# Two-hop graph kernel: row pairs of the second hop behind every second row block, eight-row segments at the end, one addition per group's sums

## The edit

- The four segments of four rows become two of eight rows: (104, 112) and (112, 120).
- In the segments behind the first, the seven banks of a group are reduced into `group_sums`, and one addition of 128x896 adds them to `H`.
- `LATE` falls from 34 to 6: only the six pairs of piece 0 are made in segment NS, behind its group 5. The other 56 are made in the second hop's first group, behind row blocks 0, 2, 4 and so on to 110. All 124 row blocks of that group are written out on TensorE without a loop.
- VectorE copies those 56 pairs and not ScalarE. In that group VectorE does for each even row block: the copy of the pair, then the cast of the row block four further on. ScalarE only converts.
- SP's and POOL's programs are the same but for the shorter list of segments.

```
-    SEGS = [[(0, 48), (48, 80), (80, 96), (96, 104), (104, 108), (108, 112), (112, 116), (116, 120), (120, RB)],
+    SEGS = [[(0, 48), (48, 80), (80, 96), (96, 104), (104, 112), (112, 120), (120, RB)],
...
-        LATE = PIECES[5][0] // 2
+        LATE = PIECES[0][1] // 2
+        def late_pair(row):
+            n = LATE + row // 2
+            return n if row % 2 == 0 and n < ROW_PAIRS else None
...  (ScalarE, segment NS)
-                if ig >= 3:
-                    for n in pairs_of(ig - 3):
+                if ig == 5:
+                    for n in pairs_of(0):
                         copy_rows(1, n)
...  (TensorE: the same in segment NS; then, the second hop's first group)
             e.wait_ge(s_rows_in, ROW_PAIRS + LATE)
-            for slot in range(RING * LATE_ROUNDS):
-                n, a = slot // RING, slot % RING
-                hop_block(1, 0, 0, n, a, hop_in[:, slot, :])
-                if LATE <= LATE + slot - LATE_SLOT < ROW_PAIRS:
-                    rows_from_windows(1, LATE + slot - LATE_SLOT)
-            e.wait_ge(s_rows_in, 2 * ROW_PAIRS)
-            hop(1, 0, 0, LATE_ROUNDS, rounds_of(1, 0))
+            for row in range(RB):
+                if row == 2 * (ROW_PAIRS - LATE):
+                    e.wait_ge(s_rows_in, 2 * ROW_PAIRS)
+                hop_block(1, 0, 0, row // RING, row % RING, hop_in[:, row, :])
+                if (n := late_pair(row)) is not None:
+                    rows_from_windows(1, n)
...  (VectorE, segments of the first hop)
-                        if added_banks >= 2:
-                            e.wait_ge(s_added2, added_banks - 1)
-                        taken = take_bank(0, seg, ig, j, added[:, j % 2, :, :])
-                        e.wait_ge(s_taken, taken)
-                        nc.vector.tensor_tensor(node_sums(ig, j), node_sums(ig, j), added[:, j % 2, :, :], ALU.add)\
-                            .then_inc(s_added2, 1)
+                        taken = take_bank(0, seg, ig, j, node_sums(ig, j) if seg == 0 else
+                                          group_sums[:, 2 * j:2 * j + 2, :])
+                    e.wait_ge(s_taken, taken)
+                    if seg > 0:
+                        link(nc.vector.tensor_tensor(H[:, nodes(ig), :], H[:, nodes(ig), :], group_sums[:, :, :], ALU.add))
...  (VectorE, the second hop's first group)
-            convert_counts(1, 0, 0, 0, rounds_of(1, 0))
+            def copy_late(row):
+                if (n := late_pair(row)) is not None:
+                    e.wait_ge(s_wide, ROW_PAIRS + n + 1)
+                    nc.vector.tensor_copy(hop_in[:, 2 * n:2 * n + 2, :].rearrange("p a f -> p (a f)"),
+                                          last_bank[:, 0:6 * D]).then_inc(s_rows_in, 1)
+            def convert_row(row):
+                a, n0 = row % RING, loads_before(1, 0, 0) + row // RING
+                e.wait_ge(s_a[a], (n0 + 1) * 16)
+                e.wait_ge(s_afree[a], n0 + 1)
+                nc.vector.tensor_copy(ring[:, a, :, :], raw[:, a, :, :]).then_inc(s_conv[a], 1)
+            convert_row(0)
+            convert_row(2)
+            for row in range(0, RB, 2):
+                copy_late(row)
+                if row + RING < RB:
+                    convert_row(row + RING)
```

More of the change, by code:

```diff
@@ L240, in gnn_two_layers @@
         assert HOME_FIRST[-1] == RB
-        added = sb("added", [P, 2, 2, D])
         dst_g = OH_all[:, :, :].rearrange("p k e -> p (k e)").bitcast(i32)
@@ L340, in gnn_two_layers @@
         s_taken = sem("banks_taken")
-        s_added2 = sem("banks_added")
         s_rows = [[sem(f"rows_gathered{q}_{s}") for s in range(S)] for q in range(2)]
@@ L434, in pairs_of @@
             return range(PIECES[n][0] // 2, PIECES[n][1] // 2)
-        LATE = PIECES[5][0] // 2
-        LATE_SLOT = 4
-        LATE_ROUNDS = -(-(LATE_SLOT + ROW_PAIRS - LATE) // RING)
+        LATE = PIECES[0][1] // 2
+        def late_pair(row):
+            n = LATE + row // 2
+            return n if row % 2 == 0 and n < ROW_PAIRS else None
         put_to = counts.rearrange("r c -> (r c)").rearrange("(n a) -> n a", a=1)
@@ L901, in copy_rows @@
                                      last_bank[:, 0:6 * D], ACT.Copy).then_inc(s_rows_in, 1)
[L903 to L907, removed]
             for ig in range(IG):
@@ L919, in _ @@
                     store_parts(1, ig - 1)
-                if ig >= 3:
-                    for n in pairs_of(ig - 3):
+                if ig == 5:
+                    for n in pairs_of(0):
                         copy_rows(1, n)
-            for n in pairs_of(4):
-                copy_rows(1, n)
             store_parts(1, IG - 1)
@@ L935, in last_deviation @@
                 nc.scalar.activation(std[:, nodes(ig)], var[:, nodes(ig)], ACT.Sqrt).then_inc(s_dev, 1)
[L937 to L949, removed]
+            convert_counts(1, 0, 0, 0, rounds_of(1, 0))
             for ig in range(1, IG):
@@ L1132, in _ @@
                     close_banks()
-                    if seg == NS and ig >= 3:
-                        for n in pairs_of(ig - 3):
+                    if seg == NS and ig == 5:
+                        for n in pairs_of(0):
                             rows_from_windows(1, n)
-            for n in pairs_of(4):
-                rows_from_windows(1, n)
             def transpose_h2(ig, part):
@@ L1465, in _ @@
             e.wait_ge(s_parts, IG)
-            added_banks = 0
             for seg in range(NS):
@@ L1471, in _ @@
                     for j in range(len(hop_bank)):
-                        if seg == 0:
-                            take_bank(0, seg, ig, j, node_sums(ig, j))
-                            continue
-                        if added_banks >= 2:
-                            e.wait_ge(s_added2, added_banks - 1)
-                        taken = take_bank(0, seg, ig, j, added[:, j % 2, :, :])
-                        e.wait_ge(s_taken, taken)
-                        nc.vector.tensor_tensor(node_sums(ig, j), node_sums(ig, j), added[:, j % 2, :, :], ALU.add)\
-                            .then_inc(s_added2, 1)
-                        added_banks += 1
-            e.wait_ge(s_added2, added_banks)
+                        taken = take_bank(0, seg, ig, j, node_sums(ig, j) if seg == 0 else
[3 more added lines that the diff above has]
+                        link(nc.vector.tensor_tensor(H[:, nodes(ig), :], H[:, nodes(ig), :], group_sums[:, :, :], ALU.add))
             link(nc.vector.tensor_tensor(H[:, :, :], H[:, :, :], U[:, :, :], ALU.add))
```

## The computation

```
x_t  = mlp(x);  e_t = mlp(edge_attr)
msgs = x_t[src] * e_t * dp_scale
out  = x + segment_sum(msgs, dst) * res_w              # then norm, gamma, beta
x1   = layernorm(x + out)

deg  = number of edges with this destination, plus 1   # a loop at each node
w_e  = deg[src]**-0.5 * deg[dst]**-0.5
h    = x1
for hop in range(2):
    h = segment_sum(w_e * h[dst], src)                 # with the loops
out2 = layernorm(x1 + h @ W.T + b)
```

## The kernel as it stood

| | us |
|---|---|
| median of three runs (9919.83 to 9924.2) | 9923.74 |
| the profiled execution: its own time | 9939.66 |
| its span in the trace | 9937.9 |

### Profiler output for the unedited kernel

How to read it: one execution, slowest core, us unless ns; L and a number is a source line. 1 busy time by engine, 2 the same in 40 slices (tenths; PEclk the granted TensorE clock), 3 DMA queues, 4 the chain that set the end, 5 groups by cost and what they waited for, 6 DMA issues and landing times.

```text
span 9937.9 us, 125640 instructions
## 1 busy us (share of the span) xinstructions
PE 5524.2 (56%) x39252; PEld 4364.7 (44%) x39253; DVE 4060.4 (41%) x9268; ACT 2703.4 (27%) x3084; POOL 6327.4 (64%) x6293
## 2 busy tenths in 40 slices
PE   4566655555555666666500000039407687769999
PEld 2444443434434444444300000039307575559998
DVE  3655544444444655555540000014203355535555
ACT  1222222222222222222100000026204342246766
POOL 2777777777777777777787777778777777000000
PEclk9756555555555566655555555569758787779999
DMA  5777411111111111111111000026204342246655
GB/s 169 255 247 248 158 36 35 36 35 35 36 35 35 36 35 34 36 35 34 41 39 42 0 0 0 0 64 174 73 0 132 106 119 70 86 124 183 191 183 168
DMA packets 658793, 836.21 MB, mean 84 GB/s; under 512 B 295468, under 2 KB 521160, under 8 KB 657872
## 3 DMA queue, kind: packets, MB, share of 16 engines
q1 hardware_dynamic: 430816, 721.24, 23.2%
q0 software_dynamic: 200800, 103.24, 5.8%
q10 hardware_dynamic: 27018, 9.90, 0.4%
HBM read 604.47 MB, written 229.32 MB: 84 GB/s over the span
## 4 chain that ended last, share of the span: by engine, by line
POOL 58%; issue 19%; PE 16%; DVE 3%; SPq 2%; DMA 1%; ACT 0%; DVEq 0%; POOLq 0%; ACTq 0%
POOL arena L761 29%; POOL counts L775 29%; PE bank L1088 8%; PE compared L1088 4%; PE sums L1088 2%; DVE added L1451 2%; SPq L656 1%; SPq L657 1%; DMA digits<-H 1%; DVE arena L1446 1%; PE bank L979 0%; PE bank L990 0%; SPq L555 0%; PE bank L987 0%; DVE H L1451 0%
## 5 line engine op out<-in xcount | busy, mean ns | idle before, releaser
L775 POOL DMA_INDIRECT counts<-weight,cell x3125 | 3293.7, 1054 | 953.5 <-issue 953.5
L761 POOL DMA_INDIRECT arena<-node_rows,idx x3125 | 2998.0, 959 | 1090.6 <-issue 952.2
L891 ACT ACTIVATE arena<-arena 128x1792 bf16<-128x1792 uint8 x864 | 1462.8, 1696 | 2957.6 <-DMA arena<-counts 2314.3
L1088 PE MATMUL compared<-arena 128*128 (+1 forms) x6944 | 1191.0, 255 | 1932.0 <-DVE arena L1446 1891.5
L1446 DVE CAST arena<-arena 128x1792 bf16<-128x1792 uint8 x854 | 934.0, 1100 | 2829.9 <-DMA arena<-counts 2278.0
L1088 PE MATMUL bank<-arena 128*128 (+1 forms) x13888 | 1523.5, 256 | 0.0
L1088 PEld LDWEIGHTS compared<-arena 128*128 128x128 bf16 x6944 | 647.5, 101 | 1964.7 <-issue 1870.6
L1088 PEld LDWEIGHTS bank<-arena 128*128 128x128 bf16 x13888 | 1253.2, 102 | 10.7
L857 ACT ACTIVATE H<-bank 128x512 bf16<-128x512 f32 x500 | 253.3, 507 | 3339.6 <-DVE bank L1356 3339.4
L1356 DVE TENSOR_TENSOR bank<-bank,arena 128x512 f32<-128x512 f32 x500 | 293.6, 587 | 1800.0 <-DMA arena<-node_rows,idx 1459.9
L1044 PE MATMUL bank<-b2e,ones_b 3*128 3x512 bf16 x500 | 249.1, 498 | 1072.2 <-DVE H L1366 1072.2
(11 more groups left out here) (223 smaller groups left out, 4908.8 us busy)
## 6 DMA issues: line engine op xcount, KB each, us to landing
arena<-counts SPq DMA_DIRECT2D x1736, 224.0 KB
counts<-X SPq DMA_DIRECT2D x124, 1568.0 KB
arena<-in_edge_attr SPq DMA_DIRECT2D x125, 448.0 KB
arena<-node_rows,idx POOLq DMA_INDIRECT x3125, 2.5
counts<-weight,cell POOLq DMA_INDIRECT x3125
arena<-hop_parts SPq DMA_DIRECT2D x248, 48.0 KB, 1.8
hop_parts<-OH ACTq DMA_DIRECT2D x14, 672.0 KB, 4.4
digits<-H SPq DMA_DIRECT2D x12, 781.2 KB
```

The lines of the kernel that those rows point to most:

```text
L761: e.indirect_dma_start(out=rows[:, q, k, :], out_offset=None, in_=node_rows, in_offset=bass.IndirectOffsetOnAxis(ap=idx[:, q, k:k + 1], ax ...
L775: e.indirect_dma_start(out=put_to, out_offset=bass.IndirectOffsetOnAxis(ap=cell[:, t:t + 1], axis=0), in_=weight[:, t:t + 1], in_offset=No ...
L891: nc.scalar.activation(ring[:, a, :, :], raw[:, a, :, :], ACT.Copy).then_inc(s_conv[a], 1)
L1088: mm = nc.tensor.matmul(o, ring[:, a, b, :], moving, start=False, stop=False)
```

## Timing with the edit

Faster: a run takes 0.8% less time than it did.

| | before | after |
|---|---|---|
| median of three runs | 9923.74 | 9843.39 (9843.33 to 9843.65) |
| the profiled execution's own time | 9939.66 | 9843.33 |
| its span | 9937.9 | 9841.6 |

80.4 us less; the ratio is 0.992 with an interval of 0.9898 to 0.9943, that is 56 to 101 us less. The forecast was 9839, the range 9822 to 9870.

A forecast was written before the change was run, and what follows sets the result against it. Mostly POOL and its issue gaps bound the kernel; behind the first layer puts, then backlog, then SP's windows. First hop 84.8 us earlier, windows 0, pairs 0.2: 85 us less, 9923.7 to 9839, range 9822 to 9870.

The forecast's parts named there:

- Where the gain lies: First hop ends 84.8 us earlier, from fewer segments and additions less waits for puts; SP's windows 0, second hop's pairs +0.2.
- The rule for the puts: First hop: segments to rows 112 and 120 need puts 3000 and 3100; row blocks start 7.0 us behind the put.
- rival (c): Puts beside VectorE: missing additions free them, put 3100 some 16 us earlier; 101 us less, 9823; chance 0.07.
- One addition per group: 1.17 us less for each: First hop's groups: turnaround 5.61 us against 6.78, so eight-row groups take 17.46 us instead of 18.63; bounds 0 to 2.3.
- Rival (d): First hop's groups: the addition saves nothing, 18.63 us stays; 8 us less gain, 9847; chance 0.07.
- The two waits give back 71 us: Before the two new segments: waits of 51 and 17 us for puts, plus 2 x 1.6, give back 71.2 us.
- The last segment: Segment to row 120: row blocks from 8404.2, 1.6 + 7 x 17.46 us, segment NS's first row block at 8528.0.
- The pairs: Second hop's first group: 48 pairs instead of 16 beside the row blocks, copies hidden; sum -0.2 us, bounds -5 to +20.
- (b): Second hop's first group: TensorE waits for each copy, 2.1 us for each of 48 pairs; +16 us, 9940; chance 0.03.
- (e): Second hop's first group: copies keep TensorE at a rhythm of 0.4 us more per pair; 9859; chance 0.12.
- Rival (a): First hop: the wait for puts does not bind, pace alone counts; 155 us less, 9769; chance 0.03.
- The median: Whole kernel: 85 us off the median of the runs, 9923.7 to 9839; chance of the forecast 0.68.

The follow-up runs named there:

- e1: Kernel before with only the segments changed, eight-row (104,112) and (112,120) in place of four of four rows: 9854.8 us, ratio 0.9926.
- e3: Kernel before with only the pairs changed (LATE 6, VectorE copies them), segments and additions as before: 9930.4 us, ratio 1.0004.
- e4: Changed kernel with the second hop's pairs made and copied as before: 9845.3 us, ratio 0.9921.
- e0: Kernel before run once more, unedited, with its own profile: 9926.8 us, ratio 1.0, span 9928.4.
- e6: e2 with a second VectorE instruction of 1.09 us behind every group's addition: 9928.3 us, ratio 1.0005.
- e2: Kernel before with only one addition of 128x896 per group, four-row segments and pairs as before: 9918.2 us, ratio 0.9989.
- e7: Changed kernel with 60 of 124 windows issued by POOL instead of SP: 9782.9 us, ratio 0.9858.
- e5: e2 without the addition from the third segment on, those sums left out of the result: 9863.7 us, ratio 0.9938.
- e8: Changed kernel with each group's addition moved behind VectorE's first two casts for the next group: 9841.8 us, ratio 0.9913.

## Looking back

### Why the prediction was right, and where it was not

*Where the gain lies* was right: the segments give 73 of 80 us (e1), the additions little on top, the pairs nothing (e3, e4), and SP's windows stay (207.2 us). In the traces the size was right too, more closely than in the medians. From put 2750 to the end of the span it is 2040.8 us before (2040.1 in e0) and 1957.0 after: 83 to 84 us less, 85 forecast.

*The rule for the puts* was right. The last segment waits for put 3100, and its first row block stands 6.9 us behind that put (7.0 forecast). The put itself came at 8391.88 (8397.2): in this execution put 2750 was 12.5 us earlier than in the profile of before, while the 350 puts took 507.2 us instead of the 500 forecast. That is against rival (c), which had them faster by 16 us. The trace of the kernel before already speaks against its premise. A put beside nothing takes 0.97 us; of the 52.7 us that the 350 puts took beyond that, 51.7 lie on 124 puts that ran beside a cast, and the 104 puts that ran beside an addition and no cast hold 1.0 us together. After the change it is 59.8 of 61.1 us on 142 puts beside a cast, and 1.5 us on 21 beside the long addition and no cast. So a put beside a cast costs 0.42 us more as before, and more puts met a cast, with nearly as many casts (110 and 112); why more met one is open. The Trainium skill says on its page SBUF — State Buffer, section "SBUF: two separate sides", that a VectorE operation with two SBUF inputs takes the shared port pair against a GpSimd operation that reads SBUF. The 1.0 us on 104 puts does not show that here; in e6, with two long operations per group, it is 5.5 us on 50 puts. The measurement decides.

*One addition per group: 1.17 us less for each* was wrong as a mechanism. The turnaround itself fell by 0.97 us in four-row groups (6.78 to 5.81) and by 0.9 in eight-row groups (6.9 to 6.0), a little less than 1.17. The step that failed is the next one, that the pitch falls by as much as the turnaround. The sentence that the shorter gap would not keep the clock up was true, but I left out that it can lengthen the stretch at the half level (3.7 to 5.9 us in e2). In the sixteen-row segment the pitch was 27.3 us (27.5 before): nothing instead of 1.17. In a four-row group it gives nothing (e2). In an eight-row group it gave more, 17.1 against 18.63, 1.5 us. The forecast for the whole change came out by luck in this term: only seven groups behind put 3100 count, and these have eight rows; for e2, where the same sum covers 42 groups, it was wrong by 40 us. Rival (d), no gain from the addition, is what a profile of four-row groups would show.

*The two waits give back 71 us* was right in kind: SP waits 59.5 and 27.7 us at its queue. The forecast was made at the row blocks, 51 + 1.6 and 17 + 1.6 us, and there the pitches give 53 and 20. *The last segment* took 117.9 us instead of 123.8, 5.9 less, from the shorter pitch, and that made up for most of the 7.2 us by which the puts were slower. Two terms were off and cancelled.

*The pairs:* two row blocks and a pair in 2.475 us (2.46 forecast), the copy on VectorE 0.56 us (0.3 to 0.56 given), no idle time in front of the pairs. From SP's last window to the group's end it is +0.6 us where I had -0.2; the start behind the windows fell by the 2.5 us forecast (row block 16 stands 3.8 us behind SP's last window, 8748.90 - 8745.11, instead of 6.3), and the 108 row blocks with their pairs took 3.1 us more, 2.3 forecast. Rivals (b) and (e) did not come about. Rival (a) is excluded by the waits.

*The median* fell by 80 and not 85 us. The runs of before spread from 9917 to 9935, and put 2750 alone stood between 7882.9 (e7) and 7897.1 in the traces, so 5 us are not to be explained.

### What to carry to other kernels

Where TensorE drops to its half level in the gap between two groups, the period of a group need not follow the gap. Here a microsecond off the turnaround gave nothing (e2), 1.5 (eight-row groups) or 1.7 us (e5), because the full level came back later or earlier in the row blocks. Read the pitch of the groups and the duration of the first matmuls, and not the gap alone; fewer, longer groups were the sure gain here. When work is split so that it can start early, the last pieces count twice: each has its turnaround, and the one that waits for the last input is followed by its whole length. And count who issues DMAs: an idle engine's queue was worth 60 us here, three quarters of what the change gave.

### What the runs showed of the hardware that was not expected

- TensorE at its half level: after a turnaround of 6.8 us the row blocks ran at 1.2 GHz for 3.7 us, after one of 5.8 us for 5.9 us, and the group's pitch was 13.65 us both times (before, e2). For eight-row groups 6.0 and 4.5 us of turnaround gave 3.5 and 5.9 us at the half level and pitches of 17.1 and 17.0 us (after, e8). What fixes the moment at which the full level comes back, no run here shows.
- POOL's queue issues a window DMA with an address read from a table every 1.52 us (0.53 us of it busy), about as fast as SP's 1.45.
- The same 350 puts took 499.1 us (before), 501.4 (e0), 498.8 (e3), 504.9 (e1), 506.1 (e2), 507.2 (after) and 500.2 (e8, which has the long addition too), with some 110 casts of VectorE beside them. In before and after all but 1.0 and 1.3 us of what the puts took beyond 0.97 us each lies on puts that ran beside a cast. So the long addition isn't the cause of the slower puts; how the casts fall upon the puts is what differs, and what sets that is left open.
